# Mixer decays: a scan over the diagonal blocks, the off-diagonal block as an outer product on ScalarE, an unpadded B

### Which function is being tuned?

```python
dt = softplus(dt + dt_bias)
a = jnp.exp(dt * -jnp.exp(A_log))
db = dt[..., None, None] * x[..., None] * Bh[:, :, :, None, :]
def combine(e1, e2):
    a1, s1 = e1
    a2, s2 = e2
    return (a1 * a2, a2[..., None, None] * s1 + s2)
states = lax.associative_scan(combine, (a, db), axis=1)[1]
y = jnp.einsum('blhps,blhs->blhp', states, Ch) + D_param[None, None, :, None] * x
```

### What was edited?

The decays land in a buffer of their own, `raw`, of one slot, and the columns are reordered: the 129 columns of keys 128 to 255 first, then the 128 diagonal columns of keys 0 to 127, together 257, and last the off-diagonal 129 columns of keys 0 to 127. VectorE scans only the first 257 columns of a head, from `raw` into `dec`. The last 129 columns are the last scanned column of the diagonal block times the running product of the decays from token 128 on; this running product is made once in the preparation, and ScalarE multiplies it out (`spread_tail`, an activation with a scale per partition, 4 in a unit). In VectorE's list the scan of the next unit moves ahead of `invert`. The load of the next decays waits for the scan and the spread of the present ones, not for `heads`. B is kept without the zero rows, and C B^T uses 32 rows of TensorE.

```diff
             def batch(b):
                 ...
-                        if not (static(b) and b == 0 and g == 0):
-                            sp.wait_ge(heads_done, u)
+                        sp.wait_ge(scanned, GH * u + GH)
+                        sp.wait_ge(spread, GH * u + GH)
...
-                for r in range(4):
-                    rows = slice(SD * r, SD * r + SD)
-                    ins = A(bz[rows, :, r, :], acc[rows, 1, :, :], ACT.Silu)
-                ins.then_inc(activated, 1)
+                A(bs[:, :, :], acc[:, 1, :, :], ACT.Silu).then_inc(activated, 1)
+
+            def spread_tail(n, s):
+
+                act.wait_ge(scanned, GH * n + GH)
+                if not (static(n) and n < 2):
+                    act.wait_ge(heads_done, n - 1)
+                for h in range(GH):
+                    A(dec[:, s, h, L:LC], raw[:, h, L:LC], ACT.Identity, scale=dec[:, s, h, L - 1:L]).then_inc(spread, 1)
...
                         if not first:
                             square(u - 1, (g - 1) % 4, None if starts else tile + nt)
+                        spread_tail(u + 1, (g + 1) % 2)
                         if half is not None:
                             residual(tile + Mamba.OUT, q + Mamba.OUT, b - 1, half)
...
-                    nc.vector.tensor_tensor_scan(dec[:, s, h, :], dec[:, s, h, :], ident[:, :], 0.0,
+                    nc.vector.tensor_tensor_scan(dec[:, s, h, 0:L], raw[:, h, 0:L], ident[:, :], 0.0,
                                                  ALU.mult, ALU.add).then_inc(scanned, 1)
...
-                dve.wait_ge(scanned, 4 * n + 4)
+                dve.wait_ge(spread, GH * n + GH)
                 TT(dec[:, s, :, :], dec[:, s, :, :], bcast(pg[:, 0:LC], 1, GH), ALU.mult).then_inc(weighted, 1)
...
                         output(u - 1, (g - 1) % 4, (g - 1) % 8)
+                    if not (last(b) and g == GROUPS - 1):
+                        scan(u + 1, (g + 1) % 2)
                     if not Mamba.starts(b, g):
                         invert(u - 2, tile + nt)
...
                     if g == 0:
                         tail_weights(b)
-                    if not (last(b) and g == GROUPS - 1):
-
-                        scan(u + 1, (g + 1) % 2, 16 * (4 * b + (g + 1) // 2 + 1))
```

More of the change, by code:

```diff
@@ L33 @@
 GH = HEADS // GROUPS
-LC = 2 * L - P
+L1 = L - P
+LC = L + L1
 SD = 32
@@ L392, in _ @@
             sp.dma_start(nw[:, :], t["norm_w"]).then_inc(small_in, 16)
-            sp.dma_start(keep["ident"][:, 0:L], t["ident"]).then_inc(small_in, 16)
-            sp.dma_start(keep["ident"][:, L:LC], t["ident"][:, 0:L - P]).then_inc(small_in, 16)
+            sp.dma_start(keep["ident"][:, 0:L1], t["ident"][:, 0:L1]).then_inc(small_in, 16)
+            sp.dma_start(keep["ident"][:, L1:L], t["ident"][:, 0:P]).then_inc(small_in, 16)
             def load_h(i, g):
@@ L423, in _ @@
             four(3)
-            sp.wait_ge(a_ready, 3)
+            sp.wait_ge(a_ready, 7)
             for g in range(4):
@@ L561, in _ @@
             act.wait_ge(dt_ready, 2)
-            A(keep["a"][:, :, 0:L], sq[:, 0, :, :], ACT.Exp).then_inc(soft_act, 1)
+            A(keep["a"][:, :, L1:L], sq[:, 0, :, 0:P], ACT.Exp).then_inc(soft_act, 1)
+            A(keep["a"][:, :, 0:L1], sq[:, 0, :, P:L], ACT.Exp).then_inc(soft_act, 1)
         @block.vector
@@ L630, in _ @@
             TS(sq[:, 0, :, :], dtr[:, :, :], vec[:, 2:3], -200.0, ALU.mult, ALU.max).then_inc(dt_ready, 1)
-            dve.wait_ge(soft_act, 3)
-            nc.vector.tensor_copy(keep["a"][:, :, L:LC], keep["a"][:, :, P:L]).then_inc(a_ready, 1)
+            dve.wait_ge(soft_act, 4)
+            nc.vector.memset(xc[:, 0, 0, 0:L1], 0.0).then_inc(a_ready, 1)
+            nc.vector.memset(keep["a"][:, :, L1:L1 + 1], 0.0).then_inc(a_ready, 1)
+            dve.wait_ge(a_ready, 2)
+            for i in range(4):
+                nc.vector.tensor_tensor_scan(keep["a"][:, i, L:LC], keep["a"][:, i, 0:L1], xc[:, 0, 0, 0:L1], 1.0,
+                                             ALU.mult, ALU.add).then_inc(a_ready, 1)
+            dve.wait_ge(a_ready, 6)
             nc.vector.memset(keep["a"][:, :, 0:1], 0.0).then_inc(a_ready, 1)
-            dve.wait_ge(a_ready, 2)
-            nc.vector.memset(keep["a"][:, :, L:L + 1], 0.0).then_inc(a_ready, 1)
             for m in range(2):
@@ L724, in sem @@
             return ctx.enter_context(nc.semaphore("m_" + name))
-        L1 = L - P
         xn = sb("m_xn", [P, 2, KT, L], F16)
@@ L735, in mamba_phase @@
         xs, zs = sb("m_xs", [P, 4, 2, L]), sb("m_zs", [P, 4, 2, L])
-        bz = sb("m_bz", [P, 2, 4, L])
+        bs = sb("m_bs", [P, 2, L])
         cs = sb("m_cs", [P, 2, L])
         xt = sb("m_xt", [P, 2, 2, 2 * P])
+        raw = sb("m_raw", [P, GH, LC])
         dec = sb("m_dec", [P, 2, GH, LC])
@@ L756, in mamba_phase @@
         xn_in, h_in, h1_out = sem("xn_in"), sem("h_in"), sem("h1_out")
-        dec_in = [sem(f"dec_in{i}") for i in range(2)]
+        raw_in = sem("raw_in")
         piece_in, piece_out = ([sem(f"piece_{x}{j}") for j in range(3)] for x in ("in", "out"))
@@ L766, in mamba_phase @@
         squared, hi_done, lo_done, h1_done = sem("squared"), sem("hi_done"), sem("lo_done"), sem("h1_done")
-        xt_done, scanned, weighted = sem("xt_done"), sem("scanned"), sem("weighted")
+        xt_done, scanned, spread, weighted = sem("xt_done"), sem("scanned"), sem("spread"), sem("weighted")
         tailp_done, tailw_done, tail_step = sem("tailp_done"), sem("tailw_done"), sem("tail_step")
@@ L789, in _, with decays @@
             sp.dma_start(cw[:, :, :], t["conv_w"]).then_inc(small_in, 16)
-            def decays(n, b, g, s):
-                sp.dma_start(dec[:, s, :, :].rearrange("p h l -> p (h l)"),
+            def decays(b, g):
+                sp.dma_start(raw[:, :, :].rearrange("p h l -> p (h l)"),
                              scratch["a"].rearrange("b (g h) l -> b g (h l)", h=GH)[b, g].partition_broadcast(P)
-                             ).then_inc(dec_in[s], 16)
-            decays(0, 0, 0, 0)
+                             ).then_inc(raw_in, 16)
+            decays(0, 0)
             def load_h(b, half):
@@ L840, in batch @@
                     if not (last(b) and g == GROUPS - 1):
-                        if not (static(b) and b == 0 and g == 0):
-                            sp.wait_ge(heads_done, u)
+                        sp.wait_ge(scanned, GH * u + GH)
+                        sp.wait_ge(spread, GH * u + GH)
                         if g < GROUPS - 1:
-                            decays(u + 1, b, g + 1, (g + 1) % 2)
+                            decays(b, g + 1)
                         else:
-                            decays(u + 1, b + 1, 0, 0)
+                            decays(b + 1, 0)
                     if g in store_at:
@@ L902, in heads @@
                         rows, cols = slice(HD * hh, HD * hh + HD), slice(HD * h, HD * h + HD)
-                        nc.tensor.matmul(py[q][rows, 0:L], xt[:, s, 0, cols], dec[:, s, h, 0:L], start=True, stop=False)
-                        ins = nc.tensor.matmul(py[q][rows, P:L], xt[:, s, 1, cols], dec[:, s, h, L:LC], start=False, stop=True)
+                        nc.tensor.matmul(py[q][rows, 0:L], xt[:, s, 0, cols], dec[:, s, h, L1:LC], start=True, stop=False)
+                        ins = nc.tensor.matmul(py[q][rows, P:L], xt[:, s, 1, cols], dec[:, s, h, 0:L1], start=False, stop=True)
                 ins.then_inc(heads_done, 1)
@@ L919, in out_project @@
                              lambda k: keep["o_lo"][:, k, cols], lambda k: yn_hi[:, k, :], lambda k: yn_lo[:, k, :])
-            pe.wait_ge(consts, 8)
+            pe.wait_ge(consts, 5)
             pe.wait_ge(xn_in, 16)
@@ L944, in c_times_b @@
                         if g == 0:
-                            pe.wait_ge(tailp_done, b + 1)
+                            pe.wait_ge(tailp_done, 4 * b + 4)
                             nc.tensor.matmul(pg[:, 400:408], ones[:, :], tailp[:, :, :].rearrange("p t r -> p (t r)"),
@@ L949, in c_times_b @@
                             pe.wait_ge(tailw_done, 2 * b + 2)
-                        nc.tensor.matmul(pg[:, 0:L], bz[:, g // 4, g % 4, 0:P], cs[:, g // 4, :], start=True, stop=True)
-                        nc.tensor.matmul(pg[:, L:L + L1], bz[:, g // 4, g % 4, P:2 * P], cs[:, g // 4, P:L],
-                                         start=True, stop=True).then_inc(cb_done, 1)
+                        of = slice(SD * (g % 4), SD * (g % 4) + SD)
+                        nc.tensor.matmul(pg[:, L1:LC], bs[of, g // 4, 0:P], cs[of, g // 4, :],
+                                         start=True, stop=True, tile_position=(SD * (g % 4), 0))
+                        nc.tensor.matmul(pg[:, 0:L1], bs[of, g // 4, P:2 * P], cs[of, g // 4, P:L], start=True, stop=True,
+                                         tile_position=(SD * (g % 4), 0)).then_inc(cb_done, 1)
                     if g == 0:
@@ L1080, in residual @@
```

(22 more changed lines are left out.)

### What does the profiler show before the change?

The page is one execution under the profiler, slowest core; times in us unless marked ns, Lnnn a source line. Parts: engine busy times, 40 slices in busy tenths (PEclk is TensorE's granted clock), DMA queues, the critical chain, the costliest instruction groups (busy, mean ns, idle before and its releaser), DMA issues. The chain is left out here.

```text
span 3630.0 us, 63923 instructions
## 1 busy us (share of the span) xinstructions
PE 2970.0 (82%) x23688; PEld 2466.3 (68%) x23688; DVE 2525.9 (70%) x3306; ACT 1592.9 (44%) x2767; POOL 1334.0 (37%) x1242
## 2 busy tenths in 40 slices
PE   0554647988898888888888887886799999999999
PEld 0553535776676677667666676664588888888888
DVE  8994959889888988988898989894423233232232
ACT  0113526556555655565556556654423223232231
POOL 4661305544555464546545544561100010000100
PEclk9999869998999899899999999997899999999999
DMA  1027622222222222122122212223000000000000
GB/s 54 0 47 181 199 57 73 86 73 78 81 76 72 87 82 77 62 95 84 68 71 85 94 68 71 82 82 137 24 25 13 13 25 13 25 13 13 25 13 13
DMA packets 86299, 230.21 MB, mean 63 GB/s; under 512 B 10400, under 2 KB 28320, under 8 KB 85792
## 3 DMA queue, kind: packets, MB, share of 16 engines
q1 hardware_dynamic: 83744, 217.92, 18.5%
q10 hardware_dynamic: 2304, 8.42, 0.7%
HBM read 179.25 MB, written 47.06 MB: 62 GB/s over the span
## 5 line engine op out<-in xcount | busy, mean ns | idle before, releaser
L869 PE MATMUL m_pi<-m_xn,w_hi 128*128 128x257 f16 x4608 | 845.8, 288 | 30.9 <-DMA m_xn<-scratch_xn 17.9
L1184 DVE TENSOR_TENSOR_SCAN m_dec<-m_dec,ident 128x386 f32<-128x386 f32 x512 | 683.2, 1393 | 85.5 <-DMA m_dec<-scratch_a 83.5
L869 PE MATMUL m_pi<-m_xn,w_lo 128*128 128x257 f16 x2304 | 658.0, 286 | 0.0
L869 PEld LDWEIGHTS m_pi<-m_xn,w_hi 128*128 128x128 f16 x4608 | 464.0, 103 | 136.3 <-issue 21.3
L1166 DVE SCALAR_TENSOR_TENSOR m_acc<-m_xb,m_cw,m_acc 128x257 f32<-128x257 f32 x960 | 473.0, 560 | 81.6 <-ACT m_acc L1005 81.5
L1604 ACT ACTIVATE f_sg<-f_pg,ws_ug 128x257 f32<-128x257 f32 x256 | 122.1, 477 | 727.9 <-PE f_pg L1519 727.8
L1656 DVE SCALAR_TENSOR_TENSOR f_mid<-f_pu,ws_ug,f_sg 128x257 f32<-128x257 f32 x256 | 124.3, 486 | 437.0 <-PE f_pu L1519 437.0
L1519 PE MATMUL f_pg<-f_x,ug_hi 128*128 128x257 f16 x2048 | 355.3, 274 | 16.6 <-issue 9.6
L1519 PE MATMUL f_pu<-f_x,ug_hi 128*128 128x257 f16 x2048 | 354.3, 274 | 0.0
L1273 POOL TENSOR_TENSOR m_tailx<-m_xs,m_tailw 128x2 f32<-128x2 f32 x128 | 25.1, 196 | 867.3 <-DVE m_yg L1217 770.6
L869 PE MATMUL m_pi<-m_yn_hi,o_hi 128*128 128x257 f16 x1024 | 283.2, 277 | 5.5 <-POOL m_yn_lo L1291 5.5
(11 more groups left out here) (219 smaller groups left out, 6621.4 us busy)
## 6 DMA issues: line engine op xcount, KB each, us to landing
m_dec<-scratch_a SPq DMA_DIRECT2D x128, 772.0 KB, 4.0
p_wst<-in_W_in SPq DMA_DIRECT2D x16, 576.0 KB, 5.0
p_hb<-scratch_h SPq DMA_DIRECT2D x16, 514.0 KB, 6.0
scratch_xn<-p_xsp ACTq DMA_DIRECT2D x16, 514.0 KB, 4.6
m_xn<-scratch_xn SPq DMA_DIRECT2D x16, 514.0 KB, 4.4
m_hb<-scratch_h SPq DMA_DIRECT2D x32, 257.0 KB, 3.8
scratch_h<-m_h SPq DMA_DIRECT2D x32, 257.0 KB, 3.3
f_h<-scratch_h SPq DMA_DIRECT2D x16, 514.0 KB, 4.4
```

What stands on the lines that cost most here:

```text
L869: ins = nc.tensor.matmul(dst, w(k), x(k), start=k == 0 and m == 0, stop=k == k_tiles - 1 and m == 2)
L1184: nc.vector.tensor_tensor_scan(dec[:, s, h, :], dec[:, s, h, :], ident[:, :], 0.0, ALU.mult, ALU.add).then_inc(scanned, 1)
```

### How long did it take before?

| what | value |
|---|---|
| time, median of 3 runs | 3635.61 us (3634.52 to 3636.71) |
| the profiled execution's own time / span | 3631.61 / 3630.0 us |
| whole span: PE, DVE, ACT, POOL busy | 82%, 70%, 44%, 37% |
| 1200 to 1600 us (mixer): PE, DVE, ACT, POOL busy | 339.00, 361.30, 235.45, 212.69 of 400 us |
| 1000 to 1400 us: scan, mean of one of 104 | 1400 ns |
| 1000 to 1400 us: ACT instruction of the evacuation (L1003, L1005), 4 in a `pair_x` | 561, 558 ns |
| 1000 to 1400 us: DVE waiting for DMA ahead of the scan | 16.5 us in 3 waits |
| 1000 to 1400 us: DVE reciprocal (`invert`), mean | 1754 ns |

### What was expected?

The prediction took a ring through VectorE, GpSimd and ScalarE, about 12.1 us, to bound ordinary units. Gaining 2.7 and losing 3.5 us per batch gave about +0.8, roughly 10 us over 16 batches: 3645 us, range 3570 to 3695.

### Did it help?

Slower: a run takes 2.7% more time than it did.

The changed kernel takes 3737.81 us (median of 4 runs, 3728.02 to 3740.49), the kernel before 3636.16 us beside it: a ratio of 1.0273, 95% interval 1.0254 to 1.0293. It is some 100 us slower; the prediction had 3645 us and a range up to 3695.

The account below looks back on a forecast made before the run.

Parts of the forecast that it names:

- ordinary units: About three of a batch's eight units, where VectorE is the limit; about 0.9 us gained each, some 2.7 us per batch.
- ring: Convolution, output, scan, reciprocal, normalise, `high`, evacuation and handoffs in an ordinary unit close a cycle of about 12.1 us.
- four scans: VectorE's scans of one unit at 257 of 386 columns: 2.4 us clean, 3.1 us beside GpSimd's gate.
- ScalarE's product (the spread): ScalarE's multiplication for the off-diagonal columns: estimated 1.4 us, hidden behind reciprocal and tokens.
- The sum: Gain of 2.7 us against loss of 3.5 us per batch: about +0.8 us per batch, roughly 10 us over 16 batches.
- The batch end: Two scans now fall between convolutions at the batch's end instead of one; no size of its own given.
- The feared loss: Invert, normalise and second residual addition stand behind the scan waiting for its DMA; evacuation and decays later, 3.5 us per batch.
- The strongest case for a faster kernel: Late decays do not hold up the ring: 2.7 to 4.5 us per batch remain, about 3575 us; faster 0.38.

### Why was the prediction wrong?

**The main cause.** The change cuts VectorE's scan, but makes ScalarE's off-diagonal product wait for that scan and VectorE's weighing wait for the product. To hide this round trip the scan was moved ahead of the reciprocal (invert), and this place is the main cause of the loss: with the scan put back to the end of VectorE's list (and the product to the end of ScalarE's) the kernel took 3659.7 us instead of 3737.8. The 78 us are a net figure, since the early place does hide the round trip: the weighing waits 2.4 us for the product in the whole run, and 91.3 with the scan put back. With the product's wait for the scan taken away from that kernel as well, the factor of the scanned column left out, it took 3572.9 us, 87 less, and 68 less than the 3640.7 us of the kernel before in that comparison. So the split without the round trip gains 68 us, and the change loses more than that in either order: 87 us with the scan last, 165 us (3737.8 against 3572.9) with the scan ahead. A part of these 87 and 165 us may belong to the product's instructions, which are shorter without the factor (0.30 us against 0.39); in ordinary units ScalarE had time to spare, in the others this was not separated. The single slot, the unpadded B and the C B^T on 32 rows stayed in all these kernels and were not tried by themselves.

**What was right.** It was said that VectorE's convolution, output, scan and reciprocal, GpSimd's normalise, ScalarE's `high` (the 16-bit high part of the normalised values) and its evacuation of the next projection would close into a ring of about 12.1 us per ordinary unit (one in which VectorE alone set the pace before), in place of a gain of the whole scan. From convolution to convolution it is 11.99 us from unit 2 to 3 and 12.00 from 6 to 7. The sizes behind it are near: 2.4 us foreseen for four scans with GpSimd quiet, 2.44 measured; 3.1 beside GpSimd's gate, 3.47 measured, which a shorter normalise (1.09 us, 1.28 foreseen) makes up in part; 1.4 us for ScalarE's product (the spread), 1.28 measured; and the weighing didn't wait for it in those units.

**The step that failed: what stands behind the scan.** The sum counted what follows invert on one path only, normalise to `high` to the evacuation, and found +0.8 us per batch; the cycle grew by 6.96. Two followers of the reciprocal were left out, and so stood in the sum at nothing.
- `tail_weights`, VectorE's weights for the last token's own key, comes once a batch behind scan and invert, and the C B^T of the next unit waits for it. TensorE waited 4.01 us there, 1.12 before, and then ran at a granted clock of 0.50 for 4.34 us. With `tail_weights` moved to between the third and fourth scan, which halved these waits, the kernel took 3695.0 us, about 43 us less.
- GpSimd's sum of squares stands behind its normalise, and TensorE's matmul for the norm waits for it, 2.01 us in unit 2, where TensorE sets the pace. With the two swapped the kernel took 3726.2 us, about 12 us less, though nearly all of TensorE's waits for that sum were gone.

**The batch end had no price.** The prediction named it ("two scans now fall between convolutions instead of one") but gave it no term in the sum. The stretch from the convolution for unit 7 to the first one of the next batch grew by 2.87 us, from 15.83 to 18.70. VectorE is at work in it but for one wait of 1.23 us, for the load of the second decays; the two scans take 6.57 us where one took 6.03, and the convolution ahead of them 3.96 us where it took 2.79. Yet with the second scan moved out the kernel took 3733.6 us, not told from the change: the stretch was still 17.98 us, and the convolution now waited 2.58 us for ScalarE, whose path over `high`, the deviation and the table loads is nearly as long. No run isolates that path.

**The feared loss did not come.** The prediction put a loss of 3.5 us per batch on the late load of the decays, at the scan that waits for it between the convolutions for units 4 and 5. That scan did wait longer, 6.28 us against 5.25, but the time from the convolution for unit 4 to that for unit 5 went from 19.44 to 19.41 us, and from there to unit 6 from 13.05 to 12.76. The first of these two is 19.41 us also with the scan last, with and without the round trip, so the place of the scan doesn't set it. The ordinary units gained 2.02 us per batch, 2.7 foreseen. So the forecast near zero was two errors that partly hid each other, a loss that didn't come and larger ones not seen.

**The strongest case for a faster kernel** was that the late decays don't hold up the ring, and 2.7 to 4.5 us per batch remain, about 3575 us. The condition came true and the time did not. The kernel with the scan last and without the round trip took about that, 3572.9 us, for another reason: there the ordinary unit is 11.78 us, shorter than the 12.86 before by what the scan beside GpSimd is shorter (5.85 to 4.78 us at the end of the list), and VectorE waits for nothing in it.

### What carries over to other kernels?

When work of a busy engine is given in part to an idle one, look at whether the result has to come back within the same iteration: here the instructions cost 1.28 us in a unit on an engine that had been 44% busy, but with the round trip the kernel took 87 us more than without it, since both engines work through their lists in order. Moving a step forward in a list to hide such a wait delays every step that it passes; follow each of those to all its waiters on every other engine, the rare ones (once in eight units) too, and ask of each whether TensorE stops there. A wait of TensorE can cost more than its length when the granted clock falls behind it (0.50 for 4.34 us here), or much less when the time is given back later, as with the sum of squares: only a run tells.

### What did the runs show of the hardware?

Scan and GpSimd slow each other, both ways. Four scans of 257 columns took 2.44 us with GpSimd quiet, 3.47 beside the gate and 4.78 beside normalise, sum and low part; of 386 columns 3.52 and 5.85 us. GpSimd's smallest product, over 2 columns, took 0.51 us beside a scan and 0.19 without. Timeline of GpSimd in the kernel after, first with a scan under way on VectorE (1126.81 to 1130.28), then ahead of the next scan (1136.17):

```profile
1126.97 0.51 POOL L1289 TENSOR_TENSOR m_tailx<-m_xs,m_tailw 128x2 f32<-128x2 f32 x1 [2.34 <-DVE m_yg L1234]
...
1135.16 0.19 POOL L1289 TENSOR_TENSOR m_tailx<-m_xs,m_tailw 128x2 f32<-128x2 f32 x1
```

The Trainium skill tells of this in "SBUF — State Buffer", SBUF: two separate sides: VectorE instructions with two SBUF inputs and GpSimd instructions that read SBUF share a pair of ports, and whichever starts first holds it for its whole instruction. The trace agrees as far as it goes: the product over 2 columns took 0.32 us more beside the scans, which is less than one scan (2.44 / 4 = 0.61 us). Cutting the columns to two thirds gained 1.08 us per unit in the quiet (3.52 to 2.44) and no more beside GpSimd (5.85 to 4.78): what GpSimd adds does not shrink with the scan.
